# Draining TensorE's scratch results one pair later on ScalarE, with a rebuilt prologue, statistics on VectorE and D*x on TensorE

**Trace summary.** The page is one execution under the profiler, slowest core; times in us unless marked ns, Lnnn a source line. Parts: engine busy times, 40 slices in busy tenths (PEclk is TensorE's granted clock), DMA queues, the critical chain, the costliest instruction groups (busy, mean ns, idle before and its releaser), DMA issues.

```text
span 1736.4 us, 49641 instructions; the slowest of 8 cores (1723.7 to 1736.4 us)
## 1 busy us (share of the span) xinstructions
PE 1377.5 (79%) x18064; PEld 954.2 (55%) x18064; DVE 1362.4 (78%) x1305; ACT 1232.4 (71%) x2734; POOL 1367.0 (79%) x648
## 2 busy tenths in 40 slices
PE   1447978788877888878787787978888788888887
PEld 1335656565655565555565565655555566565664
DVE  3437788778788878777878778878878798998997
ACT  2459687777759868687876978768786855655654
POOL 2007878788878879787878888878787899999998
PEclk9669999999999999999999999999999999999999
DMA  8464313122225222213132431312121411111110
GB/s 241 132 169 122 99 32 105 32 77 66 57 77 135 50 81 50 87 36 102 32 106 64 100 92 51 84 47 62 27 56 38 126 39 38 39 38 38 39 39 19
DMA packets 123601, 126.84 MB, mean 73 GB/s; under 512 B 75298, under 2 KB 108706, under 8 KB 120994
## 3 DMA queue, kind: packets, MB, share of 16 engines
q1 hardware_dynamic: 123362, 123.67, 26.2%
HBM read 89.81 MB, written 33.82 MB: 71 GB/s over the span
## 4 chain that ended last, share of the span: by engine, by line
PE 29%; issue 20%; ACT 20%; DVE 15%; POOL 11%; DMA 4%; DVEq 1%; ACTq 1%; SPq 0%; POOLq 0%
DVE ring L848 13%; PE be L459 10%; PE acc L484 9%; ACT ring L713 8%; POOL ring L935 6%; POOL us L922 4%; ACT bd L656 3%; DMA xt_sb<-x 3%; PE scr L383 3%; PE scr L432 2%; PE fpj L403 2%; ACT dump L542 2%; ACT xt_sb L572 1%; ACT dts L665 1%; ACT hst L698 1%
## 5 line engine op out<-in xcount | busy, mean ns | idle before, releaser
L848 DVE TENSOR_TENSOR_SCAN ring<-ring,hst,be 128x512 f32<-128x512 f32 x1024 | 1241.2, 1264 | 291.1 <-ACT ring L713 201.9
L935 POOL TENSOR_TENSOR ring<-ring,crep 128x1024 f32<-128x1024 f32 x512 | 1205.3, 2372 | 245.7 <-DVE ring L848 241.6
L459 PE MATMUL be<-bd,uts 64*128 64x128 f32 x8192 | 615.9, 291 | 116.0 <-DVE ring L848 114.1
L713 ACT ACTIVATE ring<-dts,a_neg 128x512 f32<-128x512 f32 x1024 | 671.7, 710 | 22.5 <-DVE ring L848 22.1
L459 PEld LDWEIGHTS be<-bd,uts 64*128 64x128 f32 x8192 | 521.2, 193 | 275.8 <-issue 275.0
L484 PE MATMUL acc<-ring,idf 64*64 64x256 f32 x8192 | 575.0, 397 | 9.8 <-POOL ring L935 9.7
L484 PEld LDWEIGHTS acc<-ring,idf 64*64 64x64 f32 x8192 | 271.1, 135 | 147.4 <-issue 39.6
L922 POOL TENSOR_TENSOR us<-dts,xnt 128x512 f32<-128x512 f32 x64 | 81.5, 1273 | 86.4 <-DMA xnt<-xns 86.4
L674 ACT ACTIVATE uts<-scr 128x512 f32<-128x512 f32 x64 | 38.1, 596 | 124.5 <-PE scr L432 124.5
L665 ACT ACTIVATE dts<-scr,bvec_sb 128x512 f32<-128x512 f32 x64 | 43.6, 681 | 94.2 <-PE scr L425 94.2
L585 ACT ACTIVATE xn<-scr 128x512 bf16<-128x512 f32 x96 | 57.3, 596 | 74.7 <-PE fpj L403 63.0
(11 more groups left out here) (79 smaller groups left out, 576.7 us busy)
## 6 DMA issues: line engine op xcount, KB each, us to landing
xt_sb<-x SPq DMA_DIRECT2D x16, 2048.0 KB, 8.7
xns<-stg SPq DMA_DIRECT2D x128, 128.0 KB, 2.4
xnt<-xns SPq DMA_DIRECT2D x64, 256.0 KB, 3.4
crep<-bcs SPq DMA_DIRECT2D x32, 512.0 KB, 5.5
xnp<-xns SPq DMA_DIRECT2D x128, 128.0 KB, 3.2
out<-f SPq DMA_DIRECT2D x128, 128.0 KB, 2.5
ring<-wcat SPq DMA_DIRECT2D x1, 3584.0 KB, 20.6
crep<-dtw SPq DMA_DIRECT2D x1, 1024.0 KB, 28.8
```

What stands on the lines that cost most here:

```text
L459: mi = T.matmul(be[q & 1][:, h * 512 + c * 128 : h * 512 + (c + 1) * 128], half(uts, g & 1)[h * 64 : h * 64 + 64, c * 128 : (c + 1) * 128] ...
L713: A.activation(half(aE[q % 3], i), half(dts, g & 1), AF.Exp, bias=0.0, scale=a_neg[:, n : n + 1]).then_inc(a_ex, 1)
L848: V.tensor_tensor_scan(out, half(aE[q % 3], i), b, hst[:, n : n + 1], Op.mult, Op.add).then_inc(v_sc, 1)
L935: G.tensor_tensor(hC[q % 5], hE[q % 3], crep[:, j * 1024 : (j + 1) * 1024], Op.mult).then_inc(g_c, 1)
```

**Timings so far.**

| | before |
|---|---|
| median of 3 runs | 1735.88 us |
| profiled execution, own time | 1737.91 us |
| its span, slowest core (others from 1723.7) | 1736.4 us |
| TensorE busy | 1377.5 us (79%) |
| VectorE busy | 1362.4 us (78%) |
| ScalarE busy | 1232.4 us (71%) |
| GpSimd busy | 1367.0 us (79%) |
| granted TensorE clock, mean of the slowest core | 0.957 |
| first scan of a pair busy in the chain | about 140 us after the start |

**Task.**

```python
xn = layernorm(x)                       # x: (4, 2048, 4096), over the last axis, eps 1e-5
# selective scan over time (A = -exp(A_log), 16 states per channel)
xp = einsum('bld,rd->blr', xn, x_proj_w);  dt_in, B, C = xp[..., :128], xp[..., 128:144], xp[..., 144:160]
dt = softplus(einsum('blr,dr->bld', dt_in, dt_proj_w) + dt_proj_b)
h_t = exp(dt*A)_t * h_{t-1} + (dt*B*xn)_t;  y_t = sum_n h_t[n] * C_t[n];  y = y + D * xn
# experts: a softmax router, top 8 of 64
w_dense = the top-8 scores of softmax(xn @ router_w.T + router_bias), else 0
ffn = xn * sum(w_dense) + w_dense @ expert_bias
out = x + y + ffn
```

**Modification.** In the loop over pairs, ScalarE's drains of `scr` (dt, ut, transposes) and its later steps for a tile stand one pair later in its order; the places of TensorE's steps stay. Row statistics of later tiles move from ScalarE (eight passes of 128x1024) to VectorE (eight `bn_stats` of 128x512, one per pair). `act_f`, which made w+D on ScalarE, is gone: GpSimd multiplies w by xn directly, and TensorE adds D*xn into the accumulator with a diagonal matrix. In the prologue all four x tiles are loaded at once (two of them into `bd` and `crep`), the projection weights come in four chunks, normalization runs a tile ahead, and VectorE makes six of the eight first diagonals in place of four. The unused "Y" kind of pair is taken out.

```diff
     for r in range(NTT):
         add(("xt2", r))
+        if r == NTT - 1:
+            add(("dt", 0))
         add(("wt", r))
-    add(("dt", 0))
     add(("ut", 0))
...
     def xt_of(r):
+
+        if r == 2:
+            return bd[:, 0:D]
+        if r == 3:
+            return crep[:, D : 2 * D]
         return xt[:, (r & 1) * D : (r & 1) * D + D]
...
     def sp_x(r):
-        if r >= 2:
-            if r - 2 < NTT:
-                SY.wait_ge(p_tr0, 8 * (r - 1))
+        if r >= NTT:
+            if r - NTT < 2:
+                SY.wait_ge(p_tr0, 8 * (r - NTT + 1))
             else:
                 SY.wait_ge(p_scr, filled(("tr", r - 2, 7)))
-        SY.dma_start(xt_of(r), d_x[r * 128 : (r + 1) * 128, :]).then_inc(l_x[r & 1], 16)
+        SY.dma_start(xt_of(r), d_x[r * 128 : (r + 1) * 128, :]).then_inc(l_x[r & 3], 16)
...
+            SY.wait_ge(p_s, (g - 2) * NJ + 1)
...
-        SY.dma_start(ring[:, 0 : NDF * 224], d_wcat[:, :]).then_inc(l_w, 16)
-        sp_x(1)
+        for i in range(4):
+            SY.dma_start(ring[:, i * 1792 : (i + 1) * 1792],
+                         d_wcat[:, i * 1792 : (i + 1) * 1792]).then_inc(l_w[i], 16)
+        for r in range(1, NTT):
+            sp_x(r)
         SY.dma_start(crep[:, 0:DH], d_dtw[:, :]).then_inc(l_dw, 16)
         SY.dma_start(crep[0:NE, DH : 2 * DH], d_eb[:, :]).then_inc(l_dw, 16)
         for r in range(NTT):
             for i in range(4):
                 sp_spill(r, i)
-            sp_x(r + 2)
+            if r == 1:
+                sp_x(NTT)
             if r >= 1:
                 sp_bc(r - 1)
                 sp_wr(r - 1)
+        sp_xn(0)
         sp_bc(NTT - 1)
+        SY.wait_ge(g_w, 6)
+        SY.wait_ge(p_tr0, 8 * NTT)
+        sp_reload(0, 0)
         sp_wr(NTT - 1)
-        sp_xn(0)
-        SY.wait_ge(g_w, 3)
-        for j in range(NJ):
+        sp_reload(0, 1)
+        sp_xp(0)
+        sp_ws(0)
+        for j in range(2, NJ):
...
             out = trb[i & 3]
-            if i == 0:
-                T.wait_ge(a_n, 4 * (r + 1))
+            T.wait_ge(a_n, 4 * r + i // 2 + 1)
...
                              half(wd16, k & 1)[:, h * HT : (h + 1) * HT], start=True, stop=False)
-        if kind(q) == "E":
-            T.wait_ge(g_c, kinds_before(q + 1, "E"))
-        else:
-            T.wait_ge(v_cd, 2 * kinds_before(q + 1, "Y"))
+            T.wait_ge(l_xn[g & 1], 16 * (g // 2 + 1))
+            for ch in (0, 1):
+                for h in (0, 1):
+                    T.matmul(acc[h * 64 : h * 64 + 64, ch * 512 : ch * 512 + HT],
+                             idd[ch * 64 : ch * 64 + 64, dc * 64 : dc * 64 + 64],
+                             half(xnt, g & 1)[ch * 64 : ch * 64 + 64, h * HT : (h + 1) * HT],
+                             start=False, stop=False)
+        T.wait_ge(g_c, q + 1)
...
         pe_xt2(NTT - 1)
+        T.wait_ge(g_w, 6)
+        pe_dt(0)
         pe_wt(NTT - 1)
-        T.wait_ge(g_w, 3)
-        pe_dt(0)
         pe_ut(0)
...
-    def act_stats(r, p):
-
-        m = p & 3
-        if p == 0:
-            A.wait_ge(l_x[r & 1], 16 * (r // 2 + 1))
-        if r > NTT or p:
-            A.wait_ge(a_st, 14 * (r - NTT) + p)
-        A.activation(dump[:], xt_of(r)[:, m * 1024 : (m + 1) * 1024],
-                     AF.Copy if p < 4 else AF.Square, bias=0.0, scale=1.0,
-                     accum_out=part[:, (r & 1) * 8 + p : (r & 1) * 8 + p + 1]).then_inc(a_st, 1)
-
     def act_chain(r):
-        n0 = 14 * (r - NTT)
-        pt = part[:, (r & 1) * 8 : (r & 1) * 8 + 8]
-        A.wait_ge(a_st, n0 + 8)
...
+
+        A.wait_ge(v_bn0, r + 1)
+        A.activation(mo(r, 4), mo(r, 1), AF.Ln, bias=eps_sb[:, 0:1], scale=1.0).then_inc(a_st, 1)
+        A.activation(mo(r, 3), mo(r, 0), AF.Copy, bias=0.0, scale=-1.0).then_inc(a_st, 1)
+        A.wait_ge(a_st, 3 * r + 1)
         A.activation(mo(r, 5), mo(r, 4), AF.Exp, bias=0.0, scale=-0.5).then_inc(a_st, 1)
-        A.wait_ge(a_st, n0 + 14)
-        A.activation(mo(r, 6), mo(r, 0), AF.Copy, bias=0.0, scale=mo(r, 5)).then_inc(a_e1, 1)
+        A.wait_ge(a_st, 3 * r + 3)
+        A.activation(mo(r, 6), mo(r, 3), AF.Copy, bias=0.0, scale=mo(r, 5)).then_inc(a_e1, 1)
 
     def act_norm(r, p):
         if p == 0:
-            if r < NTT:
-                A.wait_ge(v_nm0, r + 1)
-            else:
-                A.wait_ge(a_e1, r - NTT + 1)
+            A.wait_ge(a_e1, r + 1)
         x1 = xt_of(r)[:, p * 1024 : (p + 1) * 1024]
         A.activation(x1, x1, AF.Identity, bias=mo(r, 6), scale=mo(r, 5)).then_inc(a_n, 1)
...
-    def act_f(g):
-
-        k, dc = divmod(g, NDC)
-        if dc == 0:
-            A.wait_ge(l_ws[k & 1], 32 * (k // 2 + 1))
-        if g >= 2:
-            A.wait_ge(l_out[g & 1], 32 * (g // 2))
-        for ch in (0, 1):
-            ai = A.activation(half(f1, g & 1)[:, ch * HT : (ch + 1) * HT],
-                              wsb[:, (k & 1) * HT : (k & 1) * HT + HT], AF.Identity,
-                              bias=dvec[:, 2 * dc + ch : 2 * dc + ch + 1], scale=1.0)
-        ai.then_inc(a_f, 1)
...
+        act_chain(0)
+        for p in range(4):
+            act_norm(0, p)
         for r in range(NTT):
-            A.wait_ge(v_bn0, r + 1)
-            A.activation(mo(r, 4), mo(r, 1), AF.Ln, bias=eps_sb[:, 0:1], scale=1.0).then_inc(a_rs0, 1)
-            A.wait_ge(a_rs0, 2 * r + 1)
-            A.activation(mo(r, 5), mo(r, 4), AF.Exp, bias=0.0, scale=-0.5).then_inc(a_rs0, 1)
-            for p in range(4):
-                act_norm(r, p)
             if r >= 1:
                 act_xp(r - 1)
             act_ev(r, 0)
                 act_xt2(r - 1)
                 act_sm(r - 1)
                 act_mean(r - 1)
-            act_ev(r, 4)
-            act_ev(r, 6)
-            if r >= 1:
+            if r == 0:
+                act_ev(r, 4)
+                act_ev(r, 6)
+            if r + 1 < NTT:
+                act_chain(r + 1)
+                act_norm(r + 1, 0)
+                act_norm(r + 1, 1)
+            if r:
+                act_ev(r, 4)
+            if r + 1 < NTT:
+                act_norm(r + 1, 2)
+                act_norm(r + 1, 3)
+            if r:
+                act_ev(r, 6)
                 act_wt(r - 1)
         act_xp(NTT - 1)
         act_xt2(NTT - 1)
         act_sm(NTT - 1)
+        act_dt(0)
         act_mean(NTT - 1)
         act_wt(NTT - 1)
-        act_dt(0)
+        act_ut(0)
         A.wait_ge(a_xp, NTT)
-        act_diag(0, 0)
-        act_diag(0, 2)
-        act_ut(0)
         A.wait_ge(v_set, 2)
         A.wait_ge(v_ev0, 4 * NTT)
         for q in range(NQ):
             if q == 1:
                 act_diag(0, 4)
                 act_diag(0, 6)
-            if j == 2 and g + 1 < NG:
+            if j == 3 and g + 1 < NG:
                 act_dt(g + 1)
-            if j == 4:
-                act_f(g)
-            if j == 5 and g + 1 < NG:
+            if j == 6 and g + 1 < NG:
                 act_ut(g + 1)
             if g % NDC == NDC - 1 and g + 1 < NG:
                 act_diag(g // NDC + 1, j)
             for r, ph in slots(q):
-                if 0 <= ph < 8:
-                    act_stats(r, ph)
-                if ph == 8:
+                if ph == 9:
                     act_chain(r)
-                if 9 <= ph < 13:
-                    act_norm(r, ph - 9)
-                if 14 <= ph < 22:
-                    act_ev(r, ph - 14)
-                if ph == 23:
+                if 10 <= ph < 14:
+                    act_norm(r, ph - 10)
+                if 15 <= ph < 23:
+                    act_ev(r, ph - 15)
+                if ph == 24:
                     act_xp(r)
-                if ph == 25:
+                if ph == 26:
                     act_xt2(r)
                     act_sm(r)
                     act_mean(r)
-                if ph == 28:
+                if ph == 29:
                     act_wt(r)
...
-    def dve_bn(r):
-
-        V.wait_ge(l_x[r & 1], 16 * (r // 2 + 1))
-        for m in range(8):
-            vi = V.bn_stats(bns[:, m * 6 : m * 6 + 6], xt_of(r)[:, m * 512 : (m + 1) * 512])
-        vi.then_inc(v_st0, 1)
-        V.wait_ge(v_st0, r + 1)
-        V.bn_aggr(mom[:, (r & 3) * 8 : (r & 3) * 8 + 2], bns[:]).then_inc(v_bn0, 1)
+    def dve_bn(r, m):
+
+        if m == 0:
+            V.wait_ge(l_x[r & 3], 16 * (r // 4 + 1))
+            if r:
+                V.wait_ge(v_bn0, r)
+        vi = V.bn_stats(bns[:, m * 6 : m * 6 + 6], xt_of(r)[:, m * 512 : (m + 1) * 512])
+        if m == 7:
+            vi.then_inc(v_st0, 1)
+            V.wait_ge(v_st0, r + 1)
+            V.bn_aggr(mo2(r), bns[:]).then_inc(v_bn0, 1)
...
+        for dc in range(NDC):
+            V.tensor_scalar(idd[:, dc * 64 : (dc + 1) * 64], id64[:], dvec[:, dc : dc + 1], None, Op.mult)
...
-        dve_bn(0)
+        for m in range(8):
+            dve_bn(0, m)
         for r in range(NTT):
-            V.wait_ge(a_rs0, 2 * r + 2)
-            V.scalar_tensor_tensor(mo(r, 6), mo(r, 0), -1.0, mo(r, 5), Op.mult,
```

(197 more changed lines are left out.)

**Forecast.** In blocks 0 to 2 no engine was full and ScalarE, waiting for TensorE by its order, ended last. 1736 us less 90 (three blocks at 30) and 18 (prologue) gave 1628 us, range 1590 to 1680.

**After the run.** Faster: a run takes 1.6% less time than it did.

The changed kernel takes 1707.88 us (median; 1705.79 to 1711.09) against 1735.84 us of the kernel before beside it: a ratio of 0.9838, 95% interval 0.982 to 0.9856, 28 us faster. The profiled execution of the table took 1705.79 us.

A forecast was written before the change was run, and what follows sets the result against it.

The forecast's parts named there:

- That ScalarE ends last: Blocks 0 to 2: no engine is full; ScalarE ends last, its order making it wait for TensorE's results while exps are wanted.
- most of the 62.5 us that the scans wait for exps in 390 us would go: Blocks 0 to 2, 540 to 930 us: most of the scans' 62.5 us idle behind ScalarE's exps was expected to go.
- some new waits: Blocks 0 to 2: unspecified added waiting, taking the count from 382 to 390 us a block.
- 22 us a block on VectorE: Later tiles' statistics: 32 passes a block of about 0.68 us added to VectorE, 22 us.
- The block at 390 us: Each of blocks 0 to 2: 382 us from pair times, 390 with new waits, against 420; 30 us less a block.
- 32 pairs with statistics at 3.25: Blocks 0 to 2: two scans and one statistics pass make 3.2 us on VectorE; 32 pairs taken at 3.25 us.
- 32 with transposes at 3.2: Blocks 0 to 2, where transposes and projections stand: TensorE estimated near 3.2 us a pair, for 32 pairs.
- 64 others at 2.75: Blocks 0 to 2: the remaining 64 pairs of a block taken at 2.75 us each.
- The last block's 2.69 us a pair: Last block, no tiles to prepare: 130 products in 350 us, called GpSimd's own floor, which the change leaves there.
- The prologue at 18 us less: Prologue: loads sent together shorten VectorE's 27.3 us wait for x, normalization a tile ahead hides some of 18.5 us; 18 us gained.
- D*x at 9 us a block of TensorE's time: TensorE in the blocks: eight more matmul records a group at 0.07 us each, 9 us a block.
- The way to slower: Bank emptied later holds up TensorE's next transposes; statistics on VectorE make stalls cost 5 us more per tile; near 1790 us; slower 0.05.

**Why the prediction was wrong.**

The forecast was 1628 us, in a range of 1590 to 1680; the time was 1707.9. The direction was right and the gain, 28 us, was about a quarter of the 108 us forecast.

**Main cause.** The gain came from the new place of ScalarE's drains in its order, and three other parts of the change took more than half of it back. The kernel before with only this order (ScalarE's drains and its later steps for a tile one pair later) took 1662.7 us, 73 us off its 1735.3; the changed kernel with the old order put back took 1766.2 us, slower than before. The drains used to stand one pair after TensorE's step. That step stands behind TensorE's work for the pair, which waits for the scans (92.0 us between 160 and 1300 us), and for ut it waits for GpSimd's dt*x too (44.6 us), while ScalarE's exps may run up to two pairs ahead of the pair in scan. Each early drain held ScalarE until TensorE had caught up, and the exps behind it came late: the scans waited 187.6 us for exps between 160 and 1300 us, and 30.3 us with the order alone. The Trainium skill, page "Trainium Architecture — The Big Picture", section "Inside one NeuronCore", says that each engine has its own instruction stream and that they meet only at semaphores; the traces agree, as moving the waits alone took those 187.6 us to 30.3, and taking the work off ScalarE with the waits in their old places took them only to 149.1.

**Where the rest of the 73 us went.** The statistics on VectorE cost 27 us (1681.0 us with them back on ScalarE, for 1707.9). The loads of all x tiles at once cost 12.9 us (1695.0 with two of them held). D*x on TensorE, with w+D off ScalarE, cost about 5 us, within the noise of that comparison (1703.1 with w+D back on ScalarE). 1735.3 - 72.6 + 26.9 + 12.9 + 4.8 = 1707.3 us. That this closes so well is in part luck, for the terms are not independent: the order is worth 72.6 us in the kernel before and 58.3 us in the changed one. The new order of the prologue's normalization and diagonals was not run by itself; with two loads held pair 8 starts at 154.4 us, for 154.8 before, so it neither gained nor lost by then.

**Step by step.** A tile's steps are spread over 28 pairs, phases 0 to 27, with the statistics in phases 0 to 7.

- That ScalarE ends last, and that most of the 62.5 us that the scans wait for exps in 390 us would go: right, 6.6 us are left. But the prediction put two causes side by side, the work taken off ScalarE and the later drains, and only the second one pays. And the scans' whole idle time went from 77.6 to 49.8 us only, as their wait for TensorE's dt*B*x went from 8.3 to 29.8 us, which the prediction put at "some new waits".
- That moving the statistics to VectorE is a gain: this is the step that failed in kind. The prediction priced 22 us a block on VectorE but never compared with leaving them on ScalarE, which had the time once its waits were gone. The pairs of phases 0 to 8 took 3.02 us in the mean with the passes on VectorE and 2.63 with them on ScalarE.
- The block at 390 us, from 32 pairs with statistics at 3.25, 32 with transposes at 3.2 and 64 others at 2.75, plus 8 us for new waits: mis-sized. It took 403 to 406 us. The pairs with statistics were priced too high (3.02), those with transposes too low (3.50), and the 64 others were not free: 2.54 in the normalization phases, but 3.48 in the tile's last phases and 3.04 in the block's last 16 pairs. The last block's 2.69 us a pair was no measure for them. The start was off too: a block of the kernel before took 415 us and not 420.
- The last block, which the prediction left as it was, took 335.4 us for 341.4; with the order alone it took 336.6.
- The prologue at 18 us less: wrong in sign. The prediction saw that the loads share the bandwidth and only asked when x arrives. The write-out of the first normalized tile, 7.9 us before, took 21.4 us behind them, and pair 8 started 12.0 us later.
- D*x at 9 us a block of TensorE's time: its records filled 10.5 us in 390 us, so the term was near, and at most about 5 us in all reached the end.
- The way to slower, TensorE held by the bank emptied later: its transposes did wait longer for the drains of dt (18.0 us for 14.8 between 160 and 1300 us), far from enough to turn the result.

**What to carry to other kernels.**

When an engine is idle and another one waits for it, look at what stands ahead of the wanted work in its order before taking work off it: here one step later for the drains was worth 73 us, while 155 us less busy time on ScalarE with the drains in their old places (1077.8 for 1232.4 us) left the kernel 31 us slower than it was, with the costs that came along. A bundle of edits can hide a loss larger than a third of its best part, so price each moved piece on the engine that receives it, at the phase where it lands, and against leaving it where it is. Big loads sent early on one queue delay the small writes behind them that free buffers, here from 7.9 to 21.4 us.

**What the runs showed of the hardware.**

Scans issued back to back overlap. One takes 1263 ns by its record, but 247 of them filled 300.4 us, 1.22 us each, and in the pairs where nothing else holds them (phases 8 and 27 of the changed kernel, blocks 1 and 2) the next pair starts after 2.36 to 2.37 us. The timeline of the changed kernel has two scans in 2.45 us:

```profile
605.10 2.45 DVE L813 TENSOR_TENSOR_SCAN ring<-ring,hst,be 128x512 f32<-128x512 f32 x2 [4.61 <-ACT ring L676]
```

A tiny operation of VectorE can be long beside a busy GpSimd. The 128x1 operation of the softmax weights took 220 ns in the prologue of the kernel before and 2119 ns among the pairs (groups by line, 0 to 150 us, then 540 to 930 us):

```profile
L811 DVE SCALAR_TENSOR_TENSOR wdt<-smx 128x1 f32<-128x1 f32 x4 | 0.9, 220 | 0.4
```

```profile
L811 DVE SCALAR_TENSOR_TENSOR wdt<-smx 128x1 f32<-128x1 f32 x4 | 8.5, 2119 | 0.4
```

The timeline of the kernel before shows one of them beside GpSimd's product (start us, us):

```profile
820.51 2.38 POOL L935 TENSOR_TENSOR ring<-ring,crep 128x1024 f32<-128x1024 f32 x1 [1.67 <-DVE ring L848]
...
820.78 2.12 DVE L811 SCALAR_TENSOR_TENSOR wdt<-smx 128x1 f32<-128x1 f32 x1
```

All 96 of them among the pairs of the kernel before, over the 8 cores, and all 96 of the changed kernel start within a product of GpSimd and end 12 to 21 ns after it (2101 to 2133 ns each); the 64 in the two prologues have no product beside them and take 218 to 221 ns. So the operation waits for the product to end. The Trainium skill, page "Trainium Architecture — The Big Picture", section "What this means for kernel authors", says that VectorE and GpSimd share a port pair under an exclusive lock; the ends of these records agree with that. Not every operation of VectorE waits so: the scans take 1266 ns beside the same products. The pair of phase 26, where the operation stands, takes 5.9 us in the kernel before and in the changed one alike.

The issue of a DMA itself can be held. In the prologue of the changed kernel one of the first eight write-outs took 16192 ns to issue; the median was 515:

```profile
L243 SPq DMA_DIRECT2D xns<-stg x8: 360/515/16192, 30.7 to 54.7; - x8
```

On the 8 cores the longest such issue took 14.8 to 16.4 us, and 2.8 to 3.9 us with the loads of two x tiles held.
